# One key tile in four masked by integer products on GpSimd, its other work three half steps later

**Profile.** The page is one execution under the profiler, slowest core; times in us unless marked ns, Lnnn a source line. Parts: engine busy times, 40 slices in busy tenths (PEclk is TensorE's granted clock), DMA queues, the critical chain, the costliest instruction groups (busy, mean ns, idle before and its releaser), DMA issues.

```text
span 322.4 us, 14654 instructions
## 1 busy us (share of the span) xinstructions
PE 267.2 (83%) x6218; PEld 181.3 (56%) x6218; DVE 254.4 (79%) x685; ACT 216.4 (67%) x457; POOL 101.6 (32%) x218
## 2 busy tenths in 40 slices
PE   3309798889987999999999989999999998876522
PEld 1103365656754675778666656787677655543321
DVE  5209988999986799878889999987798997373672
ACT  3003387768875687787789877878667868794543
POOL 5846925302740474354235000733010001000100
PEclk9999999999999799999999999999999999999555
DMA  4614993710253036234313600250300000000000
GB/s 130 160 60 128 202 310 125 149 51 5 100 113 93 3 120 141 70 79 141 62 54 95 151 11 6 86 118 29 94 5 4 3 5 3 21 2 3 0 16 18
DMA packets 20374, 23.90 MB, mean 74 GB/s; under 512 B 2358, under 2 KB 17622, under 8 KB 19542
## 3 DMA queue, kind: packets, MB, share of 16 engines
q1 hardware_dynamic: 19484, 22.25, 26.1%
q10 hardware_dynamic: 826, 0.72, 0.8%
HBM read 13.38 MB, written 9.37 MB: 71 GB/s over the span
## 4 chain that ended last, share of the span: by engine, by line
PE 54%; DVE 14%; DMA 8%; ACT 7%; issue 7%; POOL 6%; ACTq 1%; SPq 1%; DVEq 0%; POOLq 0%
PE st L893 19%; PE pv L947 13%; PE sm L893 10%; PE side L893 8%; DMA qst<-q_scratch 3%; DVE row_max L717 3%; ACT probs L592 3%; DVE masked L720 2%; DMA q_scratch<-q_parts 2%; DMA qst<-max_rows 2%; PE side L1033 2%; ACTq L369 1%; DMA ctx_sb<-ctxT 1%; DVE bn L738 1%; ACT o_raw L599 1%
## 5 line engine op out<-in xcount | busy, mean ns | idle before, releaser
L592 ACT ACTIVATE probs<-st 128x512 f32<-128x512 f32 x256 | 149.1, 596 | 50.7 <-PE st L893 48.5
L893 PE MATMUL sm<-kst,qst 128*32 128x512 bf16 x1024 | 110.7, 386 | 19.9 <-DMA qst<-q_scratch 14.6
L893 PE MATMUL st<-qst,kst 128*32 128x256 bf16 x2048 | 111.2, 274 | 0.1
L717 DVE TENSOR_REDUCE row_max<-sm 128x1 f32<-128x512 f32 x128 | 81.9, 683 | 22.2 <-PE sm L893 20.9
L720 DVE CUSTOM_DVE_ANT_0 masked<-sm,mask_max 128x512 bf16<-128x512 f32 x128 | 84.6, 686 | 13.8 <-PE sm L893 12.1
L893 PEld LDWEIGHTS st<-qst,kst 128*32 128x32 bf16 x2048 | 68.2, 97 | 32.5 <-ACT probs L592 2.6
L947 PE MATMUL pv<-probs,vst 128*32 128x256 f32 x1024 | 83.2, 385 | 2.8 <-ACT o_raw L599 1.9
L893 PE MATMUL st<-mask_exp,id 128*32 128x512 bf16 x512 | 55.8, 380 | 3.0 <-ACT probs L592 2.1
L893 PEld LDWEIGHTS sm<-kst,qst 128*32 128x32 bf16 x1024 | 36.3, 97 | 29.0 <-DMA qst<-q_scratch 15.3
L947 PEld LDWEIGHTS pv<-probs,vst 128*32 128x32 f32 x1024 | 32.9, 110 | 15.6 <-ACT o_raw L599 7.4
L557 POOL CAST max_parts<-row_max 128x8 bf16<-128x8 f32 x32 | 6.9, 214 | 89.2 <-DVE row_max L720 65.8
(11 more groups left out here) (121 smaller groups left out, 331.1 us busy)
## 6 DMA issues: line engine op xcount, KB each, us to landing
kst<-k_scratch SPq DMA_DIRECT2D x14, 384.0 KB, 5.7
k_scratch<-k_parts SPq DMA_DIRECT2D x7, 384.0 KB, 2.9
qst<-q_scratch SPq DMA_DIRECT2D x14, 192.0 KB, 5.2
k_scratch<-k_parts SPq DMA_DIRECT2D x7, 256.0 KB, 3.1
q_scratch<-q_parts SPq DMA_DIRECT2D x7, 192.0 KB
k_scratch<-k_parts SPq DMA_DIRECT2D x10, 128.0 KB, 2.8
q_scratch<-q_parts SPq DMA_DIRECT2D x7, 128.0 KB
ctx_sb<-ctxT SPq DMA_DIRECT2D x2, 256.0 KB, 3.2
```

The costliest lines, as they stand in the source:

```text
L592: nc.scalar.activation(probs[step % NP][:, 2 * odd:2 * odd + 2, :], st[half % NST][:, :, :], ACT.Exp, scale=SCALES[layer]).then_inc(exp_do ...
L717: nc.vector.tensor_reduce(m_out, sm[count % NSM][:, :], X, ALU.max).then_inc(max_taken, 1)
L893: ins = nc.tensor.matmul(out[c:c + 32], lhsT[:, c:c + 32], rhs, start=start, stop=stop)
```

**Timings so far.**

- time, median of 3 runs: 323.81 us (321.17 to 325.44)
- the profiled execution: 324.29 us, span 322.4 us
- PE busy: 267.2 us (83%), weight loads 181.3 us (56%)
- VectorE (DVE) busy: 254.4 us (79%)
- ScalarE (ACT) busy: 216.4 us (67%)
- GpSimd (POOL) busy: 101.6 us (32%)
- chain that ended last: PE 54%, DVE 14%, DMA 8%, ACT 7%, issue 7%, POOL 6%
- matmuls that add the mask: 512, 380 ns each from start to end, 55.8 us busy

**Task.**

```python
_lenS2 = 512 - jax.random.randint(jax.random.fold_in(_rk, 8), (4,), 0, max(1, 512 // 4) + 1, jnp.int32)
_validS2 = jnp.arange(512)[None, :] < _lenS2[:, None]
mask_1x1xSxS2_ik0 = jnp.where(jnp.broadcast_to(_validS2[0:1, None, None, :], (1, 1, 256, 512)), 0, 1).astype(jnp.int32)
...
scores = jnp.einsum('bhqd,bhkd->bhqk', Q, K) / np.sqrt(D_K).astype(np.float32)
scores = jnp.where(mask == 0, -jnp.inf, scores)
attn = jax.nn.softmax(scores, axis=-1)
out = jnp.einsum('bhqk,bhkd->bhqd', attn, V)
...
x = x + _L0_xattn_ref(ctx_1024, ctx_1024, _layernorm(x, axis=-1), ...)
x = x + _L0_ffn_ref(_layernorm(x, axis=-1), ...)
x = x + _L1_xattn_ref(_layernorm(x, axis=-1), ctx_1024, ctx_1024, mask_1x1xSxS2_ik0, ...)
x = x + _L1_ffn_ref(_layernorm(x, axis=-1), ...)
```

**Change tried.** PE adds no mask in 13 of the 64 steps of layer 1: those of the first key tile of a unit, up to step 112. The four key tiles of a unit are now taken in reverse order, so that the first is the one with the last keys. POOL multiplies the bits of `probs` there, as int32, by 1 or 0, in place, once per half step (26 products of 128x512 elements). PE's product with the values of such a step comes three half steps later, behind that of the next step. POOL's other tasks come three half steps later in its own order, with no wait added to them. VectorE makes the 1-or-0 tile once, and `max_t` comes one step later where its half step meets such a step. All waits on `pv_done` go by the new order.

```diff
--- before.py
+++ after.py
@@ -40,6 +40,14 @@
 NSM = 3
 NM = 3
 NP = 4
+
+
+POOL_LAG = 3
+CAPPED = [step for step in range(STEPS) if BLOCKS[step // PER_BLOCK][0] == 1 and step % KT == 0 and 2 * step < 2 * STEPS - LEAD]
+CAP = {step: n for n, step in enumerate(CAPPED)}
+PV_AT = {2 * step + (5 if step in CAP else 2): step for step in range(STEPS)}
+PV_ORDER = [PV_AT[half] for half in sorted(PV_AT)]
+PV_PLACE = {step: n for n, step in enumerate(PV_ORDER)}
 
 
 CHAIN = {
@@ -148,7 +156,8 @@
                     add(e + step, "back_x", k, 0)
     for u in range(UNITS):
         add(KT * (u + 1) - LEAD / 2, "split_max", u, 0)
-        add(KT * (u + 1) - LEAD / 2 + 2.5, "max_t", u, 0)
+        late = KT * (u + 1) - LEAD // 2 in CAP
+        add(KT * (u + 1) - LEAD / 2 + (3.5 if late else 2.5), "max_t", u, 0)
     add(-14, "load_second", 0, 0)
     for n, step in enumerate((-1, -0.5, 1, 2, 4, 5)):
         add(step, "load_rest", 0, n)
@@ -227,6 +236,7 @@
         vst = [sb(f"vst{i}", [128, KT, H, 32]) for i in range(SLOTS)]
         mask_max = sb("mask_max", [128, QT, SK])
         mask_exp = sb("mask_exp", [128, KT, 1, S], bf16)
+        mask_one = sb("mask_one", [128, 1, S], i32)
         masked = sb("masked", [128, 2, SK], bf16)
         k_f = sb("k_f", [128, SK])
         k_rest = sb("k_rest", [128, SK])
@@ -305,6 +315,7 @@
 
         sm_filled, max_taken = sem("sm_filled"), sem("max_taken")
         st_filled, exp_done, pv_done, pv_emptied = (sem(n) for n in ("st_filled", "exp_done", "pv_done", "pv_emptied"))
+        capped = sem("capped")
         max_split = sem("max_split")
 
         filled = sem("filled")
@@ -522,8 +533,20 @@
                     flat = qst[slot][:, :, :].rearrange("p h c -> p (h c)").bitcast(f32)
                     nc.gpsimd.memset(flat[:, 1024 * (piece - 2):1024 * (piece - 2) + 1024], 0.0).then_inc(slot_set[slot], 1)
 
-            for half in range(FIRST, LAST + 1):
-                for task in TASKS.get(half, []):
+            def cap(step, upper):
+
+                pool.wait_ge(exp_done, 2 * step + upper + 1)
+                if step == CAPPED[0] and upper == 0:
+                    pool.wait_ge(mask_set, 3)
+                heads = probs[step % NP][:, 2 * upper:2 * upper + 2, :].bitcast(i32)
+                nc.gpsimd.tensor_tensor(heads, heads, mask_one[:, :, :].broadcast_to([128, 2, S]), ALU.mult).then_inc(capped, 1)
+
+            for half in range(FIRST, LAST + POOL_LAG + 1):
+                if half % 2 and half // 2 in CAP:
+                    cap(half // 2, 0)
+                if half % 2 == 0 and half // 2 - 1 in CAP:
+                    cap(half // 2 - 1, 1)
+                for task in TASKS.get(half - POOL_LAG, []):
                     kind, k, t = task
                     if kind == "split_k" and (k >= EXPANDED or t == 1):
                         wait_emptied(pool, ("proj_k", k, t))
@@ -588,7 +611,7 @@
                     layer, _b = BLOCKS[step // PER_BLOCK]
                     act.wait_ge(st_filled, half + 1)
                     if step >= NP and not odd:
-                        act.wait_ge(pv_done, step - NP + 1)
+                        act.wait_ge(pv_done, PV_PLACE[step - NP] + 1)
                     nc.scalar.activation(probs[step % NP][:, 2 * odd:2 * odd + 2, :], st[half % NST][:, :, :], ACT.Exp,
                                          scale=SCALES[layer]).then_inc(exp_done, 1)
                 if not odd and step > KT and step % KT == 1 and step // KT <= UNITS:
@@ -793,6 +816,7 @@
                     elif kind == "mask":
                         dve.wait_ge(mask_in[1], 16)
                         nc.vector.tensor_scalar(mask_exp[:, :, 0, :], maskT_i[:, :, :], 0.0, MASK_EXP, ALU.is_equal, ALU.mult).then_inc(mask_set, 1)
+                        nc.vector.tensor_scalar(mask_one[:, 0, :], maskT_i[:, KT - 1, :], 0.0, None, ALU.not_equal).then_inc(mask_set, 1)
                     elif kind == "quant_w":
                         if t == 0:
                             dve.wait_ge(w_mean_set, 1)
@@ -903,20 +927,21 @@
 
                 step, odd = n // 2, n % 2
                 k, j, kt = step // PER_BLOCK, step // KT % NJ, step % KT
+                tile = KT - 1 - kt
                 layer, b = BLOCKS[k]
                 ks, qs, u = kst[k % SLOTS], qst[k % SLOTS], step // KT
                 if kt == 0 and not odd:
                     pe.wait_ge(max_placed[u % 2], 16 * (u // 2 + 1))
                 if n >= NST:
                     pe.wait_ge(exp_done, n - NST + 1)
-                if layer == 1:
-                    if n == 2 * PER_BLOCK * AT_BLOCK[(1, 0)]:
-                        pe.wait_ge(mask_set, 2)
-                    grouped(st[n % NST][:, :, :], id16[:, :], mask_exp[:, kt, :, :].broadcast_to([128, 2, S]), start=True, stop=False)
+                masks = layer == 1 and step not in CAP
+                if masks:
+                    pe.wait_ge(mask_set, 2)
+                    grouped(st[n % NST][:, :, :], id16[:, :], mask_exp[:, tile, :, :].broadcast_to([128, 2, S]), start=True, stop=False)
                 for g in range(2):
                     h = HG * j + 2 * odd + g
-                    ins = grouped(st[n % NST][:, g, :], ks[:, h % 8, 128 * kt:128 * kt + 128], qs[:, h, :],
-                                  start=layer == 0, stop=layer == 0 or g == 1)
+                    ins = grouped(st[n % NST][:, g, :], ks[:, h % 8, 128 * tile:128 * tile + 128], qs[:, h, :],
+                                  start=not masks, stop=not masks or g == 1)
                 ins.then_inc(st_filled, 1)
 
             def scores(u, n):
@@ -936,16 +961,20 @@
 
                 k, j, kt = step // PER_BLOCK, step // KT % NJ, step % KT
                 layer, b = BLOCKS[k]
-                if step % PER_BLOCK == 0:
+                place = PV_PLACE[step]
+                if place % PER_BLOCK == 0:
                     wait_emptied(pe, ("proj_v", k, 0))
                     wait_emptied(pe, ("proj_v", k, 1))
                 u = step // KT
-                if kt == 0 and u:
+                if place % KT == 0 and u:
                     pe.wait_ge(pv_emptied, u)
-                pe.wait_ge(exp_done, 2 * step + 2)
+                if step in CAP:
+                    pe.wait_ge(capped, 2 * CAP[step] + 2)
+                else:
+                    pe.wait_ge(exp_done, 2 * step + 2)
                 for g in range(HG):
-                    ins = nc.tensor.matmul(pv[32 * g:32 * g + 32, :], vst[k % SLOTS][:, kt, HG * j + g, :],
-                                           probs[step % NP][:, g, :], start=kt == 0, stop=kt == KT - 1)
+                    ins = nc.tensor.matmul(pv[32 * g:32 * g + 32, :], vst[k % SLOTS][:, KT - 1 - kt, HG * j + g, :],
+                                           probs[step % NP][:, g, :], start=place % KT == 0, stop=place % KT == KT - 1)
                 ins.then_inc(pv_done, 1)
 
             def job(task):
@@ -1052,8 +1081,8 @@
                 for task in TASKS.get(half, []):
                     if task in JOB:
                         job(task)
-                if half % 2 == 0 and 0 <= half // 2 - 1 < STEPS:
-                    weighted(half // 2 - 1)
+                if half in PV_AT:
+                    weighted(PV_AT[half])
 
 
 def kernel(**inputs):
```

**Estimate beforehand.** PE was taken to bound the kernel in the stretches with masked blocks. The sum was 323.8 - 5.7 + 1 + 1.5 = 320.6 us; the forecast was 320.5 us, 8 times in 10 between 315.5 and 329.

**After the run.** The edit cost 0.92% of the run time.

The changed kernel takes 326.27 us (median of 20 runs) against 322.72 us before (20 runs): ratio 1.0092, 95% interval 1.0072 to 1.0113. It is slower by about 3 us. A ratio leaves out the runs that took over 1.5% more than the fastest of their kernel (here three of the changed kernel's 20 and none of before), a median leaves out none.

A forecast was written before the change was run, and what follows sets the result against it.

The forecast's parts named there:

- way to the other side: On POOL: int32 products at half rate, 2.8 us each, kernel about 340 us; chance of over 2% slower 0.20.
- PE as the bound: Stretches with masked blocks: PE busy 19.87 and 19.69 of 20 us, so most of what it sheds shortens the span.
- 5.7 us for the 26 groups of mask matmuls: On PE: 26 groups of four mask matmuls go, 0.22 us each, 5.7 us shed.
- The forecast's net of 4.7 us: On the span: the 5.7 us PE sheds, less 1 us lost where VectorE is the tighter engine.
- 1 us taken off: In the one stretch where VectorE (19.22 us) is fuller than PE (18.79): 1 us of the saving is lost.
- A product of 1.4 us on POOL: On POOL: 26 products of 128x512 at 1.4 us each, 2.8 us a step, 36 us in all.
- masked tile ready just in time: At PE's product with the values, five half steps behind the first exponential: PE waits only where POOL was at other work.
- POOL's tasks behind the products, 1.5 us on PE: Chains of blocks 2 and 4: POOL's other tasks stand behind mask products, VectorE waits, costing PE 1.5 us.
- some six waits of 1 to 3 us: VectorE waits where a norm's rstd or the residual addition falls behind a product pair: about six times, 1 to 3 us.

**Why the prediction was wrong: a shared way into SBUF, on the engine that was nearly full.**

The forecast was a small gain, 320.5 us from 323.8; the kernel became 0.9% slower (ratio 1.0092, 1.0072 to 1.0113). That the measured 326.27 us lies in the forecast's range, 315.5 to 329, comes of its width: no term of its sum, and not its way to the other side either, stood for what happened.

The main cause: while POOL (GpSimd) multiplies 128x512 elements in SBUF (1.3 us), a `tensor_scalar` of VectorE that stays in SBUF, or a `scalar_tensor_tensor` with two inputs there, is held until the product ends. In the profiled execution six of them took 1.28 to 1.51 us instead of 0.23 to 0.49, 5.8 us more in all. VectorE was busy 128.8 us of the stretch with the products (steps 48 to 116) instead of the 123.1 us that it took where POOL's products were replaced by equally placed work on a few elements; the stretch took 143.2 us instead of 137.2. That replacement, with all waits kept, brought the kernel to 318.4 us, 1.2% below the kernel before.

Point by point:

- PE as the bound, and 5.7 us for the 26 groups of mask matmuls. This held. With the order kept and no products, taking PE's masks out made the kernel 1.7% quicker, 5.4 us by the difference of two ratios; the stretch fell from 141.7 to 137.1 us and PE's busy time from 137.0 to 131.9 us. The forecast's net of 4.7 us, with 1 us taken off because VectorE is the tighter engine in one stretch, lies between the stretch's 4.6 and the ratios' 5.4, closer than these runs can tell.
- A product of 1.4 us on POOL, masked tile ready just in time. This held too: 1.27 to 1.30 us in 24 of 26, and no wait of PE for a product in the trace. The slower int32 product of 2.8 us, on which the forecast's strongest way to the other side rested, did not come.
- POOL's tasks behind the products, 1.5 us on PE. As a queue they cost nothing that was measured: with POOL occupied for about 1.0 us in each of the 26 places and all waits kept, the kernel took 318.38 us, against 318.55 us with POOL left free. In the changed kernel VectorE waited for POOL twice in the stretch, 1.6 us together, where the forecast had some six waits of 1 to 3 us.
- The step that failed is the one that was not there: the products were priced by POOL's own time and its waits alone, as if VectorE ran beside them at its usual speed. Their real price was 2.1% (1.0092 against 0.9881), 6.8 us, more than the 5.4 us that PE sheds. In the stretch it was 6.1 us (143.2 against 137.1 without products). Two things had to meet. VectorE's instructions were stretched, and VectorE, busy for 90% of the stretch, did not take that up: its idle time was 14.1 us without the hold and 14.4 us with it, so the 5.7 us of added busy time stand whole in the stretch. PE waited 4.0 us for score banks where it had waited 0.2. The forecast took PE as the bound because it was full; but VectorE's lateness reached it all the same.
- A smaller part: the new order by itself gave a ratio of 1.0049 (1.0006 to 1.0092), and the forecast had no term for it. In the stretch it was 0.6 us. Its cause was not found. The three parts are 1.6 - 5.4 + 6.8 = 3.0 us by the ratios and 0.6 - 4.6 + 6.1 = 2.1 us by the stretches. Each part is the difference from one run to the next, so the sums come to the measured loss by construction and prove nothing; the parts by ratio are uncertain by 1.4 to 1.8 us each way.

The trace of the kernel before had shown the hold, and the prediction did not use it. One pair of VectorE's norm instructions beside POOL's subtractions, and one pair where POOL is idle, in its timeline:

```profile
203.56 1.30 DVE L755 TENSOR_SCALAR z<-res,moments,rstd 128x128 f32<-128x128 f32 x2
203.63 0.40 POOL L536 CAST k_parts<-k_rest 128x256 bf16<-128x256 f32 x1
...
204.10 0.67 POOL L537 TENSOR_TENSOR k_parts<-k_rest,k_parts 128x256 bf16<-128x256 f32 x1
...
210.03 0.59 DVE L755 TENSOR_SCALAR z<-z,moments,rstd 128x128 f32<-128x128 f32 x2
```

The same form takes 1.30 us for two beside POOL's work and 0.59 us alone. POOL's instructions there are half as long as a product, and the longer-held of the two takes 0.83 us instead of 0.34.

The Trainium skill, on the page "SBUF — State Buffer", section "SBUF: two separate sides", calls the port pair that the two engines share "an exclusive lock, not a bandwidth split": a VectorE instruction in a two-port mode, or with two SBUF inputs beside a GpSimd one that reads SBUF, and a GpSimd instruction shut each other out for a whole instruction. By that rule the hold ends with one POOL instruction and not with a byte count, and the traces agree: with each product cut in four, the same two convolution instructions were held by 0.20 and 0.08 us instead of by 1.03 and 0.88. It works the other way too: a product that began at 193.99 us, 0.02 us behind a `scalar_tensor_tensor` of VectorE (`y<-tanh_y,y`, 0.69 us), took 1.81 us instead of 1.29. One measurement does not go with a hold for the whole instruction: beside a power of 128x2 elements, for which the profile has POOL busy for 0.68 us, a convolution instruction that began 0.02 us behind it kept its 0.48 us.

That VectorE is held is shown by the traces, and that the products' work in SBUF, and not POOL's occupation or the order, costs the time is shown by the runs. That the hold is all of that cost is argued and not shown: it rests on the agreement of 5.8 us held with 6.0 us of stretch, and on the products cut in four, which gave back 2.3 us net. No run kept the products and freed VectorE's instructions from them, and the work that took their place kept POOL busy for 1.0 us in each of the 26 places instead of 1.3, so that up to the 1.6 us that VectorE waited for POOL may belong to the queue.

**What to carry to other kernels.**

Before moving elementwise work in SBUF to GpSimd, list VectorE's instructions that read and write SBUF alone and fall into the same stretch, and look in the trace for ones of the same form that differ in length by two or more times: not all forms were held here, but `tensor_scalar` and `scalar_tensor_tensor` were. Price each meeting at up to one whole GpSimd instruction. Here that price was paid in full, with VectorE busy for 90% of the stretch, though PE was busier still. Shorter GpSimd instructions shorten the hold, but each had a fixed part here (four of 0.46 us against one of 1.29), which lengthens the queue behind them, and more of VectorE's instructions meet one.

**What the runs showed of the hardware that had not been expected.**

- A `tensor_scalar` of two elements a partition took 1.31 us, as long as the product of 128x512 that it met. It was held by 1.08 us, those of 128x128 by 0.93 and 0.99 us and those of 128x256 by 0.88 to 1.03 us: the hold did not grow with the size of what is held.
- GpSimd's int32 product of 128x512 elements, in place, took 1.27 to 1.30 us in 24 of 26 cases, slightly less than two of the float operations of half the size (0.68 us each on average).
- GpSimd's power of 128x2 elements, 0.68 us, held nothing: the 0.48 us instructions beside it kept their length. Occupation of the engine and occupation of SBUF are two different costs. The other way it did bite: a GpSimd product of 128x2 elements that began 0.09 us behind a convolution instruction took 0.45 us instead of its usual 0.19.
